# Weight preparation of an adaLN, attention and FFN block: rounding moved from VectorE to ScalarE and POOL, row scales placed between the down transposes

## The chip, the cores and the metric

The kernel runs on one core of a Trainium2 chip. The metric is the device time of the whole kernel in microseconds; lower is better. The kernel before takes 959.3 us (median of 3 runs, 957.78 to 960.17).

Engines: PE is TensorE, DVE is VectorE, ACT is ScalarE, POOL is GpSimd, SP is SyncE, whose queue carries most transfers.

## The reference

4096 tokens of 512 features go through one block. `x` is float32 [128, 32, 512]. Shortened:

```python
# 1. condition: weight + LoRA delta, codebook-rounded per group of 128
delta = lora_B @ lora_A * 0.5
wg = (weight + delta).reshape(512, 4, 128)
normalized = wg / exp(scale_log)
w_eff = cb[searchsorted(mid(cb), normalized)] * scale + delta
y = x @ w_eff.T
# 2. attention over 32 tokens, 32 heads, 8 kv heads, after a layernorm
#    every projection: activations rounded to 8 bit per row,
#    weights ternary: clip(round(w / mean|w|), -1, 1) * mean|w|
x = x + bitlinear(attention(rope(bitlinear(layernorm(y)))), Wo)
# 3. second condition: x @ W.T + 2 * top-2 routed LoRA (8 experts, rank 16)
# 4. FFN, 512 -> 1376 -> 512: rmsnorm, silu(gate) * up, down;
#    activations and weights rounded to 8 bit, weights per output row:
#    ws = max|W[row]| / 127 ; Wq = clip(round(W / ws), -127, 127)
x = x + ffn(cond2(x))
```

## The kernel before

The tokens are 32 tiles of 128, worked on in four slots; each tile goes through 34 stages (`cond`, `norm`, ... `down`, `out`). `ORDER` is a list written out by hand of which slot makes its next stage when, and every engine walks the same list in `rounds(stage)`. All of this comes behind the weight preparation, which is the same program text in every engine's block ahead of `rounds`. PE enters its rounds after `row_ev` 7, `w_eff_ready`, `cast_ready` and the second condition's loads. Mean subtraction of the layernorm is folded into `w_eff` (each row's mean is taken out).

Preparation, in the order in which it runs:

- SP loads the constants (identity, rotation tables, masks, ones), LoRA A and B, the condition weight `wg`, `qkv_w`, `o_w`, two FFN gate/up chunks, then the second condition's weights, and waits.
- PE makes the LoRA product (L859, `delta_mm`). POOL raises e to the scale logarithms (`scale_exp`). DVE builds `diag`, 16 blocks of the identity times a scale column (L575), and PE spreads each scale over all partitions by a product with ones (L868, `bc_mm`). DVE makes `delta`, adds it to `wg`, multiplies by the reciprocal scales to `norm` (L591), builds the second diagonal (L593), takes the smallest absolute of `norm` (L594), selects the codebook's ends (L596 to L598), and asks PE for a transpose of the minimum (L599 to L602): a branch on it decides whether a search of the codebook is needed; here it isn't. Then `quant - norm + norm` (L637, L638), times scale (L641), plus `delta` is `w_eff` (L643). Its row means are taken out (L646 to L649).
- DVE makes the ternary weights: multiply and add a large constant (L664), clamp (L667), subtract the constant to bf16 (L670). Then the rotation tables, the bf16 identity and the expert table.
- FFN gate and up rows come in 11 chunks of 128 rows (two matrices of 512 columns each), in three buffers. Per chunk: DVE takes the largest absolute of each row (L689), the scale (L691) and its reciprocal (L693); ACT multiplies by it and adds the constant (L425); POOL subtracts the constant to bf16 (L349); PE turns eight blocks (L881); ACT copies them to `w_gate` and `w_up` (L432). The next load into a buffer waits for POOL.
- The down weights follow in four chunks of 128 rows and 1376 columns: L689, L462 on ACT, L349, eleven transposes (L897), four copies (L455, L457).
- DVE builds a diagonal of all 22 gate/up scale columns (L711) and of the four down columns (L718). After the last down copy PE spreads them in seven products with ones (L904; two passes each), and DVE copies them from seven banks into `gate_s`, `up_s`, `down_s` (L721).

The first stage of the tokens is `cond`, L924 on PE.

Of the kernel before, what the change touches and what calls it, by code (L numbers as in the profile page):

```python
# [5 lines left out]
def adaln_attn_ffn_kernel(nc, d):  # L6
# [10 lines left out]
    NT, P, D = d["x_tok"].shape  # L17
# [28 lines left out]
    with ctx:  # L46
# [10 lines left out]
        consts = sb("consts", [P, d["consts"].shape[1]])  # L57
# [7 lines left out]
        mask_k, _, _ = const(G), const(HALF), const(NB * P)  # L65
# [24 lines left out]
        col_s = sb("col_s", [P, 2 * FC + KC])  # L90

# [5 lines left out]
        xt = [sb(f"xt{s}", [P, D]) for s in range(SLOTS)]  # L97
        work = [sb(f"work{s}", [P, D]) for s in range(SLOTS)]
# [4 lines left out]
        def carve(t, sizes):  # L103
# [160 lines left out]

        row_parts = [(gate_s, lo, hi) for lo, hi in FCH] + [(up_s, lo, hi) for lo, hi in FCH] + [(down_s, 0, D)]
# [3 lines left out]

        @block.sync  # L270
        def _(sp):
            sp.dma_start(consts[:, :], d["consts"]).then_inc(ld["consts"], 16)
# [22 lines left out]
            sp.wait_ge(w_eff_ready, 1)  # L295
            load_rows(0, 2, P)
            with sp.Fori(1, FC // BUFS) as i:
                for b in range(BUFS):
                    load_rows(i, b, P)
            load_rows(FC // BUFS, 0, P)  # L300
            load_rows(FC // BUFS, 1, FL)
# [16 lines left out]
            sp.wait_ge(delta_mm, 1)  # L318
            rounds(stage)
# [5 lines left out]
        def _(pool):  # L325
# [17 lines left out]
            def to_bf(c, b, dst, src, back=BUFS):  # L343
                pool.wait_ge(f_round, c + 1)
                if not isinstance(c, int) or c >= back:
                    pool.wait_ge(f_T, c - back + 1)
                if not isinstance(c, int):
                    nc.gpsimd.tensor_tensor(pool_tick[:, b:b + 1], neg_half[:, :], neg_half[:, :], ALU.add)
                nc.gpsimd.tensor_scalar(dst, src, 1.0, -MAGIC, ALU.mult, ALU.add).then_inc(f_bf, 1)  # L349

            for b in range(BUFS):
                to_bf(b, b, gu_b[b], gu_f[b])
            with pool.Fori(1, FC // BUFS) as i:
                for b in range(BUFS):
# [49 lines left out]
        def _(act):  # L404
# [32 lines left out]
            for b in range(1, BUFS):  # L437
                round_gu(b, b, P)
                out_gu(b - 1, b - 1, P)
# [667 lines left out]
```

## Time and profile before

| | |
|---|---|
| median of 3 runs | 959.3 us |
| the profiled execution | 960.4 us, its span 958.6 us |
| PE, DVE, ACT, POOL busy | 815.6, 733.5, 506.4, 494.0 us |
| first PE work of the tokens (L924) | at 120.02 us |
| DVE, `norm` to `w_eff` (L591 to L643) | 22.47 to 46.67 us |
| DVE, ternary (L664 to L670) | 51.4 to 60.8 us |
| DVE, scales of the gate/up chunks | 63.3 to 91.4 us |
| down chunks, row scales | 94.4 to 120 us |

The page cuts the span into 40 slices of 24 us; preparation is the first five. The order in time lists each engine's instructions with their start and length; what stands in brackets is the idle time ahead of one and what ended it. The chain follows the work that ended last back from step to step.

### The profile page before, as it was taken

Reading aid. Unit: us, or ns where it says so; the run is one execution under the profiler, and the core shown is the slowest. Engines: PE = TensorE matmul, PEld = TensorE weight load, DVE = VectorE, ACT = ScalarE, POOL = GpSimd, SP = SyncE. Lnnn points to the kernel's source line nnn. Section 1 sums busy time; section 2 is a strip of 40 time slices with the busy share of each in tenths; the row PEclk is TensorE's granted clock in tenths of the full one; section 3 lists DMA queues with packets and bytes.
Section 4 is the critical chain, followed back from the end, with each engine's and each line's share of the span. In section 5 each row is a group of like instructions: output and inputs, shape, how many; then the busy total and the mean of one; then the engine's idle time right before and its main releaser. Section 6 shows DMA issues by size and latency. Waiting matters only on the chain.

```text
span 958.6 us, 19640 instructions
## 1 busy us (share of the span) xinstructions
PE 815.6 (85%) x7717; PEld 444.5 (46%) x7789; DVE 733.5 (77%) x1698; ACT 506.4 (53%) x1001; POOL 494.0 (52%) x517
## 2 busy tenths in 40 slices
PE   5203578999899989999899989998999999998995
PEld 1102335554455445544555455444554455445552
DVE  4897439886888778877977698867877788779874
ACT  2027525565556555654656555655555465555563
POOL 3014234467536753576437743574367635764375
PEclk9755589999999999999999999999999999999998
DMA  9017200001100220012000210011001200130001
GB/s 329 27 54 247 97 1 2 1 1 66 67 2 1 67 67 2 1 46 88 2 2 20 81 35 1 1 67 67 2 1 66 67 2 1 34 99 2 2 4 41
DMA packets 20394, 42.32 MB, mean 44 GB/s; under 512 B 2720, under 2 KB 3264, under 8 KB 19792
## 3 DMA queue, kind: packets, MB, share of 16 engines
q1 hardware_dynamic: 19968, 40.21, 12.1%
q8 instruction: 61, 1.00, 0.4%
q0 software_dynamic: 336, 0.88, 0.4%
q14 instruction: 29, 0.24, 0.1%
HBM read 32.69 MB, written 8.39 MB: 43 GB/s over the span
## 4 chain that ended last, share of the span: by engine, by line
PE 60%; DVE 18%; ACT 9%; POOL 5%; issue 4%; DMA 3%; SPq 0%; POOLq 0%; DVEq 0%; ACTq 0%
PE bank L992 11%; PE bank L924 10%; PE bank L1009 9%; PE bank L912 5%; PE bank L1025 5%; PE bank L969 4%; PE bank L989 3%; PE bank L998 3%; PE bank L950 2%; ACT area L538 2%; PE bank L981 2%; DVE area L830 2%; DMA xT<-in_x_T 2%; DVE area L826 1%; ACT area L541 1%
## 5 line engine op out<-in xcount | busy, mean ns | idle before, releaser
L391 POOL TENSOR_TENSOR area<-area,up_s 128x512 f32<-128x512 f32 (+1 forms) x96 | 111.2, 1162 | 118.4 <-DVE area L826 118.0
L395 POOL TENSOR_TENSOR area<-area 128x512 f32<-128x512 f32 (+1 forms) x96 | 111.0, 1160 | 21.2 <-DVE area L830 17.4
L924 PE MATMUL bank<-w_eff,xT 128*128 128x512 f32 x256 | 115.9, 599 | 2.6 <-DMA xT<-in_x_T 1.7
L992 PE MATMUL bank<-w_c,area 128*128 128x512 f32 x256 | 115.1, 592 | 0.0
L538 ACT ACTIVATE area<-area,small 128x512 f32<-128x512 f32 (+1 forms) x96 | 64.9, 676 | 73.7 <-DVE area L826 73.7
L1009 PE MATMUL bank<-w_up,work_bf 128*128 128x512 bf16 (+1 forms) x376 | 89.9, 357 | 4.2 <-DVE area L830 3.5
L1009 PE MATMUL bank<-w_gate,work_bf 128*128 128x512 bf16 (+1 forms) x360 | 85.0, 356 | 6.4 <-ACT work_bf L534 5.5
L830 DVE SCALAR_TENSOR_TENSOR area<-area,bank 128x512 f32<-128x512 f32 (+1 forms) x96 | 60.5, 630 | 32.8 <-ACT area L538 32.8
L1025 PE MATMUL bank<-w_down,area 128*128 128x512 bf16 (+1 forms) x344 | 80.9, 384 | 5.1 <-ACT area L547 4.7
L826 DVE TENSOR_TENSOR area<-bank,gate_s 128x512 f32<-128x512 f32 (+1 forms) x96 | 60.2, 627 | 31.3 <-PE bank L1009 31.1
L372 POOL TENSOR_TENSOR area<-area 128x640 f32<-128x640 f32 x32 | 49.4, 1543 | 54.7 <-DVE area L748 54.7
L924 PEld LDWEIGHTS bank<-w_eff,xT 128*128 128x128 f32 x256 | 47.1, 190 | 58.6 <-issue 48.6
L541 ACT ACTIVATE area<-area,small 128x1376 f32<-128x1376 f32 x32 | 46.2, 1443 | 45.6 <-DVE small L846 45.6
L992 PEld LDWEIGHTS bank<-w_c,area 128*128 128x128 f32 x256 | 46.4, 190 | 45.8 <-issue 45.8
L375 POOL TENSOR_TENSOR area<-area,mask_h 128x512 f32<-128x512 f32 x32 | 33.3, 1039 | 61.3 <-ACT area L492 61.3
L1009 PEld LDWEIGHTS bank<-w_up,work_bf 128*128 128x128 bf16 x384 | 35.6, 98 | 46.7 <-DVE area L830 13.4
L507 ACT ACTIVATE work<-work,small 128x512 f32<-128x512 f32 x32 | 23.1, 722 | 63.3 <-DVE small L785 63.3
L1025 PEld LDWEIGHTS bank<-w_down,area 128*128 128x128 bf16 (+1 forms) x352 | 33.7, 99 | 44.7 <-ACT area L547 6.0
L369 POOL TENSOR_TENSOR work<-work,ln_b 128x512 f32<-128x512 f32 x32 | 40.8, 1274 | 26.3 <-DVE work L730 26.3
L1009 PEld LDWEIGHTS bank<-w_gate,work_bf 128*128 128x128 bf16 x384 | 34.2, 98 | 39.9 <-issue 10.1
L881 PE MATMUL bank<-ident_bf,x 128*128 128x128 bf16 (+1 forms) x88 | 11.1, 308 | 45.1 <-POOL x L349 45.1
L499 ACT ACTIVATE area<-area 128x512 f32<-128x512 f32 x64 | 38.3, 626 | 19.7 <-DVE area L753 19.7
(191 smaller groups left out, 1865.3 us busy)
## 6 DMA issues: line engine op xcount, KB each, us to landing
xT<-in_x_T SPq DMA_DIRECT2D x32, 256.0 KB, 2.8
xt<-in_x_tok SPq DMA_DIRECT2D x32, 256.0 KB, 3.0
out<-work SPq DMA_DIRECT2D x32, 256.0 KB, 2.0
area<-in_ffn_wd SPq DMA_DIRECT2D x4, 688.0 KB, 7.4
area<-in_ffn_wg SPq DMA_DIRECT2D x10, 256.0 KB, 2.6
area<-in_ffn_wu SPq DMA_DIRECT2D x10, 256.0 KB, 2.9
area<-in_w_qkv SPq DMA_DIRECT2D x1, 1536.0 KB, 15.2
consts<-in_consts SPq DMA_DIRECT2D x1, 1034.0 KB, 5.2
```

Of the source, the lines that this page charges most:

```text
L372: nc.gpsimd.tensor_tensor(rope_c[s], rope_c[s], rope_s[s], ALU.add).then_inc(qk.sem[s], 1)
L391: nc.gpsimd.tensor_tensor(hid_u[s][:, lo:hi], hid_g[s][:, lo:hi], up_s[:, lo:hi], ALU.mult).then_inc(hid_ok.sem[s], 1)
L395: nc.gpsimd.tensor_tensor(hid_u[s][:, lo:hi], hid_u[s][:, lo:hi], hid_t[s][:, lo:hi], ALU.mult).then_inc(hid_ok.sem[s], 1)
L538: A(hid_t[s][:, lo:hi], hid_g[s][:, lo:hi], ACT.Tanh, scale=steps[s][:, 11:12]).then_inc(gu_tanh.sem[s], 1)
L541: A(hid_g[s], hid_u[s], ACT.Copy, scale=q_scale[s][:, 3:4], bias=MAGIC + OFF).then_inc(hq.sem[s], 1)
L826: V.tensor_tensor(hid_g[s][:, lo:hi], B[0][:, 0:hi - lo], gate_s[:, lo:hi], ALU.mult).then_inc(gu_sc.sem[s], 1)
L830: V.scalar_tensor_tensor(hid_t[s][:, lo:hi], hid_t[s][:, lo:hi], 1.0, B[1][:, 0:hi - lo], ALU.add, ALU.mult).then_inc(gu_sc.sem[s], 1)
L912: last = TR(dst[:, i * P:(i + 1) * P], src[:, i * P:(i + 1) * P], idn)
L924: last = MM(B[1][:, :], xT[s][:, c, :], w_eff[:, c, :], start=c == 0, stop=c == KC - 1)
L992: MM(B[0][:, :], x1T[s][:, c, :], w_c2[:, c, 0:D], start=c == 0, stop=False)
L1009: last = MM(B[j][:, 0:hi - lo], work_bf[s][:, c, :], wt[:, c, lo:hi], start=c == 0, stop=c == KC - 1)
L1025: last = MM(B[0][:, :], hid_bf[s][0:n, f, :], w_down[0:n, f, :], start=f == 0, stop=f == FC - 1)
```

## The change

The rounds aren't edited. In preparation:

- **Loads.** LoRA A and B go first, the constants in two parts without the unused columns. The gate/up buffers become four, in the memory of the token tiles `xt` and `work` (now one tensor `xw`); four chunks are loaded at once, the rest as `f_T` (PE's transposes) frees a buffer. The four down loads go between the last gate/up loads. Token loads wait for the eleventh `f_T`.
- **Condition weight.** ACT makes `delta` from PSUM; DVE adds to `wg` in one fused operation per block. The second diagonal goes to POOL (`diag2`), released after DVE's second small operation; PE spreads it right after `norm`. The weight statistics come ahead of the branch. The row mean is summed on ACT and taken out on POOL, after the first down chunk's rounding.
- **Ternary weights.** ACT multiplies by the reciprocal mean (four blocks), POOL makes `min(.,1) + constant` and then `max(., constant - 1) - constant` (four blocks each), after `ste_ok`. ACT scales the rotation tables.
- **FFN chunks.** POOL multiplies by the row's reciprocal and adds the constant (with an offset of 256) in place, in one operation per 512 columns (1376 for down). ACT's rounding and POOL's pass to bf16 are gone: PE turns the low halves of the words, and ACT takes the 256 off as it copies them out as 16-bit integers. The loops are written out.
- **Row scales.** PE makes two of the seven products after each of the first three down chunks, in banks 3 and 7; ACT copies six of them out, DVE the seventh.

```diff
             sp.dma_start(loraA, d["lora_A"]).then_inc(ld["lora"], 16)
             sp.dma_start(loraB, d["lora_B"]).then_inc(ld["lora"], 16)
+            sp.dma_start(consts[:, 0:head], d["consts"][:, 0:head]).then_inc(ld["consts"], 16)
+            sp.dma_start(consts[:, head:], d["consts"][:, head + skip:]).then_inc(ld["consts"], 16)
...
+            def load_rows(c):
+                b, n = c % BUFS, gu_rows[c]
+                if c >= BUFS:
+                    sp.wait_ge(f_T, c - BUFS + 1)
                 for j, name in enumerate(("ffn_wg", "ffn_wu")):
...
+                    sp.dma_start(gu_f[b][0:n, j * D:(j + 1) * D], d[name][c, 0:n, :]).then_inc(ld_f[b], 16)
+            for c in range(BUFS):
+                load_rows(c)
...
-            sp.wait_ge(w_eff_ready, 1)
...
-            sp.wait_ge(cast_ready, 1)
-            for c in range(KC):
-                sp.dma_start(d_f[c], d["ffn_wd"][c]).then_inc(ld_d[c], 16)
+            for c in range(BUFS, FC):
+                load_rows(c)
+                q = c - (FC - KC)
+                if q >= 0:
+                    if q < 2:
+                        sp.wait_ge(w_eff_mid, 1)
+                    else:
+                        sp.wait_ge(cast_ready, 4)
+                    sp.dma_start(d_f[q], d["ffn_wd"][q]).then_inc(ld_d[q], 16)
...
             sp.wait_ge(delta_mm, 1)
+            sp.wait_ge(f_T, FC)
...
+            pool.wait_ge(ld["consts"], 32)
+            pool.wait_ge(prep, 2)
+            nc.gpsimd.tensor_tensor(diag2.rearrange("p (j n) -> p j n", n=P), rows(ident, KC * KC),
+                                    cols(sl[:, 0:KC * KC], P), ALU.mult).then_inc(diag2_ok, 1)
+            pool.wait_ge(ste_ok, 1)
+            for j, (src, _) in enumerate(ternary):
+                pool.wait_ge(tern_scale, j + 1)
+                nc.gpsimd.tensor_scalar(src, src, 1.0, MAGIC, ALU.min, ALU.add).then_inc(tern_round, 1)
+            for j, (src, dst) in enumerate(ternary):
+                pool.wait_ge(tern_round, j + 1)
+                nc.gpsimd.tensor_scalar(dst, src, MAGIC - 1.0, -MAGIC, ALU.max, ALU.add).then_inc(cast_ready, 1)
+            for c, n in enumerate(gu_rows):
+                pool.wait_ge(f_scale, c + 1)
+                for j in range(2):
+                    r = gu_f[c % BUFS][0:n, j * D:(j + 1) * D]
+                    last = nc.gpsimd.tensor_scalar(r, r, rec_s[0:n, j * FC + c:j * FC + c + 1], MAGIC + OFF, ALU.mult, ALU.add)
+                last.then_inc(f_round, 1)
             for c in range(KC):
-                to_bf(FC + c, c % 2, d_b[c % 2], d_f[c], 2)
+                pool.wait_ge(f_scale, FC + c + 1)
+                nc.gpsimd.tensor_scalar(d_f[c], d_f[c], rec_s[:, 2 * FC + c:2 * FC + c + 1], MAGIC + OFF, ALU.mult, ALU.add).then_inc(f_round, 1)
+                if c == 0:
+                    pool.wait_ge(w_mean_ok, 4)
+                    for i in range(KC):
+                        last = nc.gpsimd.tensor_scalar(w_eff[:, i, :], w_eff[:, i, :], w_mean[:, i:i + 1], 1.0, ALU.add, ALU.mult)
+                    last.then_inc(w_eff_ready, 1)
...
+            act.wait_ge(delta_mm, 1)
+            for c in range(KC):
+                A(delta[:, c * D:(c + 1) * D], psum[c][:, :], ACT.Copy, scale=0.5).then_inc(delta_ok, 1)
...
+            act.wait_ge(w_stats, 1)
+            for j, (src, _) in enumerate(ternary):
+                A(src, src, ACT.Copy, scale=wrecip[:, j:j + 1]).then_inc(tern_scale, 1)
+            for tab in (cos_t, sin_t):
+                A(tab[:, 0:D], tab[:, 0:D], ACT.Copy, scale=wmean[:, 0:1])
+                last = A(tab[:, D:QK], tab[:, D:QK], ACT.Copy, scale=wmean[:, 1:2])
+            last.then_inc(tabs_ok, 1)
+            act.wait_ge(w_eff_mid, 1)
+            for c in range(KC):
+                A(norm[:, c * D:(c + 1) * D], w_eff[:, c, :], ACT.Copy, scale=-1.0 / D, accum_out=w_mean[:, c:c + 1]).then_inc(w_mean_ok, 1)
...
+            def out_rows(r):
+                dst, lo, hi = row_parts[r]
+                act.wait_ge(row_mm, r + 1)
+                A(dst[:, lo:hi], psum[ROW_BANKS[r % 2]][:, 0:hi - lo], ACT.Copy, scale=0.5 if dst is gate_s else 1.0).then_inc(row_ev, 1)
...
+                if c < KC - 1:
+                    out_rows(2 * c)
+                    out_rows(2 * c + 1)
...
             dve.wait_ge(delta_mm, 1)
+            dve.wait_ge(ld["w"], 16)
             for c in range(KC):
-                last = V.tensor_scalar(delta[:, c * D:(c + 1) * D], psum[c][:, :], 0.5, None, ALU.mult)
+                dve.wait_ge(delta_ok, c + 1)
+                part = wg[:, c * D:(c + 1) * D]
+                last = V.scalar_tensor_tensor(part, psum[c][:, :], 0.5, part, ALU.mult, ALU.add)
             step(last)
-            dve.wait_ge(ld["w"], 16)
-            step(V.tensor_tensor(wg, wg, delta, ALU.add))
             dve.wait_ge(bc_mm, 1)
             for c in range(KC):
                 last = V.tensor_tensor(norm[:, c * D:(c + 1) * D], wg[:, c * D:(c + 1) * D], psum[4 + c][:, :], ALU.mult)
-            step(last)
-            V.tensor_tensor(diag3, rows(ident, KC * KC), cols(sl[:, 0:KC * KC], P), ALU.mult).then_inc(diag_ok, 1)
+            last.then_inc(norm_ok, 1)
+            dve.wait_ge(norm_ok, 1)
             step(V.tensor_reduce(cell[:, 0:1], norm, AX.X, ALU.min, apply_absolute_value=True))
...
             nc.vector.tensor_copy(cell[:, 1:2], cell[:, 0:1]).then_inc(near_col, 1)
+            V.tensor_copy(ident_bf[:, :], ident).then_inc(ident_ok, 1)
+            dve.wait_ge(abs_tot, 1)
+            for j, n in enumerate((D * D, D * KV, D * KV, D * D)):
+                last = V.tensor_scalar(wmean[:, j:j + 1], psum[3][:, j:j + 1], 1.0 / n, 1e-5, ALU.mult, ALU.max)
+            step(last)
+            V.reciprocal(wrecip[:, :], wmean[:, :]).then_inc(w_stats, 1)
...
+            V.tensor_tensor(quant, quant, norm, ALU.add).then_inc(ste_ok, 1)
+            dve.wait_ge(ste_ok, 1)
...
+            for c, n in enumerate(gu_rows):
+                dve.wait_ge(ld_f[c % BUFS], 32 * (c // BUFS + 1))
+                scales(c, gu_f[c % BUFS][0:n, :].rearrange("p (j n) -> p j n", j=2), gu_cols[0:n, :, c], gu_recs[0:n, :, c])
...
+            dve.wait_ge(w_mean_ok, 4)
             for c in range(KC):
-                b = (FC + c) % BUFS
                 dve.wait_ge(ld_d[c], 16)
-                dve.wait_ge(f_round, FC + c - 2)
-                scales(FC + c, d_f[c], col_s[:, 2 * FC + c:2 * FC + c + 1], f_rec[b][:, 0:1])
-            dve.wait_ge(row_step, 2 * FC + 2 * KC)
+                o = 2 * FC + c
+                scales(FC + c, d_f[c], col_s[:, o:o + 1], rec_s[:, o:o + 1])
+                if c == 0:
+                    V.tensor_tensor(dg[:, 0:2 * FC, :], rows(ident, 2 * FC), cols(col_s[:, 0:2 * FC], P), ALU.mult).then_inc(rows_diag, 1)
             V.tensor_tensor(dg[:, 2 * FC:NCH, :], rows(ident, KC), cols(col_s[:, 2 * FC:NCH], P), ALU.mult).then_inc(rows_diag, 1)
-            for r, (dst, lo, hi) in enumerate(row_parts):
-                dve.wait_ge(row_mm, r + 1)
-                V.tensor_scalar(dst[:, lo:hi], psum[r % 8][:, 0:hi - lo], 0.5 if dst is gate_s else 1.0, None, ALU.mult).then_inc(row_ev, 1)
...
+            dve.wait_ge(row_mm, len(row_parts))
+            V.tensor_copy(down_s[:, :], psum[ROW_BANKS[0]][:, 0:D]).then_inc(row_ev, 1)
             dve.wait_ge(row_ev, len(row_parts))
+            dve.wait_ge(tabs_ok, 1)
...
+            pe.wait_ge(diag_ok, 1)
+            for g in range(KC):
+                last = MM(psum[4 + g][:, :], ones, diag[:, g * D:(g + 1) * D], start=True, stop=True)
+            last.then_inc(bc_mm, 1)
+            pe.wait_ge(norm_ok, 1)
+            pe.wait_ge(diag2_ok, 1)
+            for g in range(KC):
+                last = MM(psum[4 + g][:, :], ones, diag2[:, g * D:(g + 1) * D], start=True, stop=True)
+            last.then_inc(bc_mm, 1)
             pe.wait_ge(abs_sum, 4)
             MM(psum[3][:, 0:4], ones, wabs[:, :], start=True, stop=True).then_inc(abs_tot, 1)
+            pe.wait_ge(near_col, 1)
+            TR(psum[0][0:1, 0:P], cell[:, 1:2], ident).then_inc(near_row, 1)
...
+            def scale_rows(r):
+                dst, lo, hi = row_parts[r]
+                pe.wait_ge(rows_diag, 2 if dst is down_s else 1)
+                if r >= 2:
+                    pe.wait_ge(row_ev, r - 1)
+                o = first[id(dst)] * P + lo
+                MM(psum[ROW_BANKS[r % 2]][:, 0:hi - lo], ones, scale_diag[:, o:o + hi - lo], start=True, stop=True).then_inc(row_mm, 1)
             for c in range(KC):
-                pe.wait_ge(f_bf, FC + c + 1)
+                pe.wait_ge(f_round, FC + c + 1)
                 pe.wait_ge(f_ev, FC + max(c - 1, 0))
+                src = low_half(d_f[c])
                 for f in range(FC):
...
-                    last = TR(dst[0:n, (f % 4) * P:(f % 4 + 1) * P], d_b[c % 2][:, f * P:f * P + n], ident_bf[:, :])
+                    last = TR(dst[0:n, (f % 4) * P:(f % 4 + 1) * P], src[:, f * P:f * P + n], ident_bf[:, :])
                 last.then_inc(f_T, 1)
+                if c < KC - 1:
+                    scale_rows(2 * c)
+                    scale_rows(2 * c + 1)
+            scale_rows(len(row_parts) - 1)
             pe.wait_ge(f_ev, FC + KC)
```

## Rows read from the trace of the kernel before

**Rows 1.** Busy time by stretch (start:end, length, busy us (count), PEclk, DMA share, GB/s)

```profile
120.00:958.60 838.60, 772.46 (x7544) 420.76 (x7616) 650.20 (x1568) 463.17 (x928) 467.02 (x480) 0.99 0.09 29
```

**Rows 2.** Chain that ended last, in order of time (start, us, what)

```profile
9.54 7.19 PE bank L859 x8
...
16.73 5.65 PE bank L868 x8
...
110.75 8.49 PE bank L904 x14
...
120.02 3.72 PE bank L924 x8
```

**Rows 3.** DVE in order of time (start, us, instruction, [idle before <-releaser]), first part

```profile
9.97 0.18 DVE L571 TENSOR_TENSOR sl<-sl 128x16 f32<-128x16 f32 x1
...
10.47 2.29 DVE L575 TENSOR_TENSOR area<-consts,sl 128x2048 f32<-128x2048 f32 x1
...
24.99 2.29 DVE L593 TENSOR_TENSOR area<-consts,sl 128x2048 f32<-128x2048 f32 x1
...
35.19 0.28 DVE L601 TENSOR_REDUCE cell<-bank 1x1 f32<-1x128 f32 x1 [0.56 <-PE bank L866]
...
37.22 2.29 DVE L637 TENSOR_TENSOR area<-area 128x2048 f32<-128x2048 f32 x1 [1.57 <-issue]
...
41.87 2.48 DVE L641 TENSOR_TENSOR area<-area,bank 128x512 f32<-128x512 f32 x4
...
44.38 2.29 DVE L643 TENSOR_TENSOR w_eff<-area 128x2048 f32<-128x2048 f32 x1
```

**Rows 4.** DVE in order of time, chunk scales and the large diagonal

```profile
70.95 1.22 DVE L689 TENSOR_REDUCE f_col<-area 128x2 f32<-128x1024 f32 x1 [1.56 <-DMA area<-in_ffn_wu]
...
74.55 0.81 DVE L691 TENSOR_SCALAR f_col<-f_col 128x2 f32<-128x2 f32 x1
...
75.39 0.17 DVE L693 RECIPROCAL f_rec<-f_col 128x2 f32<-128x2 f32 x1
...
91.43 3.09 DVE L711 TENSOR_TENSOR area<-consts,col_s 128x2816 f32<-128x2816 f32 x1
...
96.32 1.58 DVE L689 TENSOR_REDUCE col_s<-area 128x1 f32<-128x1376 f32 x1
```

**Rows 5.** POOL in order of time

```profile
74.29 1.04 POOL L349 TENSOR_SCALAR x<-area 128x1024 bf16<-128x1024 f32 x1
...
92.78 2.64 POOL L349 TENSOR_SCALAR x<-area 96x1024 bf16<-96x1024 f32 x1 [1.67 <-ACT area L425]
...
97.96 1.34 POOL L349 TENSOR_SCALAR area<-area 128x1376 bf16<-128x1376 f32 x1 [2.54 <-ACT area L462]
...
138.38 1.04 POOL L375 TENSOR_TENSOR area<-area,mask_h 128x512 f32<-128x512 f32 x1 [1.66 <-ACT area L492]
...
142.65 1.53 POOL L372 TENSOR_TENSOR area<-area 128x640 f32<-128x640 f32 x1 [3.23 <-DVE area L748]
```

**Rows 6.** ACT in order of time

```profile
18.27 1.91 ACT L411 ACTIVATE w_up<-area 128x2048 f32<-128x2048 f32 x1 [16.25 <-DMA area<-in_w_qkv]
...
106.45 1.36 ACT L455 ACTIVATE w_down<-bank 128x512 bf16<-128x512 bf16 x3
```

**Rows 7.** SP's queue in order of time

```profile
67.65 0.35 SPq L285 DMA_DIRECT2D area<-in_ffn_wg  x1
...
75.50 0.33 SPq L285 DMA_DIRECT2D area<-in_ffn_wg  x1
```

**Rows 8.** PE in order of time

```profile
78.41 1.03 PE L881 MATMUL bank<-ident_bf,x 128*128 128x128 bf16 x8 [1.91 <-POOL x L349]
...
105.06 1.35 PE L897 MATMUL bank<-ident_bf,area 128*128 128x128 bf16 x11 [2.27 <-POOL area L349]
```

**Rows 9.** Busy time by stretch, during the scale-row matmuls

```profile
112.00:114.00 2.00, 2.00 (x3) 0.77 (x3) 0.69 (x1) 0.00 (x0) 0.00 (x0) 0.50 0.00 0
...
116.00:118.00 2.00, 2.00 (x6) 0.85 (x5) 1.14 (x3) 0.00 (x0) 0.00 (x0) 0.92 0.00 0
```

More of the change, by code:

```diff
@@ L96, in adaln_attn_ffn_kernel @@
         xT = [sb(f"xT{s}", [P, KC, P]) for s in range(SLOTS)]
-        xt = [sb(f"xt{s}", [P, D]) for s in range(SLOTS)]
-        work = [sb(f"work{s}", [P, D]) for s in range(SLOTS)]
+        xw = [sb(f"xw{s}", [P, 2 * D]) for s in range(SLOTS)]
+        xt = [v[:, 0:D] for v in xw]
+        work = [v[:, D:2 * D] for v in xw]
         work_bf = [sb(f"work_bf{s}", [P, KC, P], bf16) for s in range(SLOTS)]
@@ L418, in _ @@
             A(spare, o_w, ACT.Abs, accum_out=wabs[:, 3:4]).then_inc(abs_sum, 1)
-            def round_gu(c, b, n):
-                act.wait_ge(f_scale, c + 1)
-                for j in range(2):
-                    r = gu_f[b][0:n, j * D:(j + 1) * D]
-                    last = A(r, r, ACT.Copy, scale=f_rec[b][0:n, j:j + 1], bias=MAGIC)
-                last.then_inc(f_round, 1)
-            def out_gu(c, b, n):
+            act.wait_ge(w_stats, 1)
+            for j, (src, _) in enumerate(ternary):
+                A(src, src, ACT.Copy, scale=wrecip[:, j:j + 1]).then_inc(tern_scale, 1)
@@ L436, in _ @@
-            act.wait_ge(abs_sum, 4)
-            for b in range(1, BUFS):
-                round_gu(b, b, P)
-                out_gu(b - 1, b - 1, P)
-            with act.Fori(1, FC // BUFS) as i:
-                for b in range(BUFS):
-                    round_gu(BUFS * i + b, b, P)
-                    out_gu(BUFS * i + (b - 1), (b - 1) % BUFS, P)
-            round_gu(FC - 2, 0, P)
-            out_gu(FC - 3, BUFS - 1, P)
-            round_gu(FC - 1, 1, FL)
-            out_gu(FC - 2, 0, P)
@@ L637, in _ @@
             step(V.tensor_tensor(quant, quant, norm, ALU.subtract))
-            step(V.tensor_tensor(quant, quant, norm, ALU.add))
+            V.tensor_tensor(quant, quant, norm, ALU.add).then_inc(ste_ok, 1)
+            dve.wait_ge(ste_ok, 1)
             dve.wait_ge(bc_mm, 2)
@@ L643, in _ @@
             V.tensor_tensor(w_eff.rearrange("p c o -> p (c o)"), quant, delta, ALU.add).then_inc(w_eff_mid, 1)
-            dve.wait_ge(w_eff_mid, 1)
-            step(V.tensor_reduce(w_mean[:, :], w_eff[:, :, :], AX.X, ALU.add))
-            step(V.tensor_scalar(w_mean[:, :], w_mean[:, :], 1.0 / D, None, ALU.mult))
-            for c in range(KC):
-                last = V.tensor_scalar(w_eff[:, c, :], w_eff[:, c, :], w_mean[:, c:c + 1], None, ALU.subtract)
-            last.then_inc(w_eff_ready, 1)
@@ L676, in _ @@
[L676 to L684 removed]
             gu_cols = col_s[:, 0:2 * FC].rearrange("p (j c) -> p j c", j=2)
+            gu_recs = rec_s[:, 0:2 * FC].rearrange("p (j c) -> p j c", j=2)
@@ L703, in _ @@
-            with dve.Fori(1, FC // BUFS) as i:
-                for b in range(BUFS):
-                    scales_gu(i, b, P)
-            scales_gu(FC // BUFS, 0, P)
-            scales_gu(FC // BUFS, 1, FL)
+            for c, n in enumerate(gu_rows):
+                dve.wait_ge(ld_f[c % BUFS], 32 * (c // BUFS + 1))
+                scales(c, gu_f[c % BUFS][0:n, :].rearrange("p (j n) -> p j n", j=2), gu_cols[0:n, :, c], gu_recs[0:n, :, c])
             dg = scale_diag.rearrange("p (j n) -> p j n", n=P)
-            dve.wait_ge(col_ok, FC)
@@ L860, in _ @@
             last.then_inc(delta_mm, 1)
-            dg = diag
-            for n in range(2):
-                pe.wait_ge(diag_ok, n + 1)
-                if n:
-                    pe.wait_ge(near_col, 1)
-                    TR(psum[0][0:1, 0:P], cell[:, 1:2], ident).then_inc(near_row, 1)
-                for g in range(KC):
-                    last = MM(psum[4 + g][:, :], ones, dg[:, g * D:(g + 1) * D], start=True, stop=True)
-                last.then_inc(bc_mm, 1)
+            pe.wait_ge(diag_ok, 1)
@@ L879, in turn_gu @@
                     dst = psum[2 * b + j][:, 0:256].bitcast(bf16)
                     for i in range(KC):
-                        last = TR(dst[:, i * P:i * P + n], gu_b[b][0:n, j * D + i * P:j * D + (i + 1) * P], ident_bf[0:n, 0:n])
+                        last = TR(dst[:, i * P:i * P + n], src[:, i * P:(i + 1) * P], ident_bf[0:n, 0:n])
                 last.then_inc(f_T, 1)
-            for b in range(BUFS):
-                turn_gu(b, b, P)
-            with pe.Fori(1, FC // BUFS) as i:
-                for b in range(BUFS):
-                    turn_gu(BUFS * i + b, b, P)
```

157 lines of the change are left out of this document (45 added, 112 removed).

## The prediction, made before the changed kernel was run

> **What bounds the kernel now.** I read the page first, then the busy time of the engines by stage, then the chain of waits up to 150 us, then the order in time of DVE, ACT, POOL, PE and SP's queue up to 130 us. By stage [rows 1], everything behind 120 us is one steady mixture of the 34 stages in which PE is busy 772 of 838.6 us; the change edits no line of it. The order in time up to there shows no full engine but hand-overs: a load, DVE, ACT, POOL, PE, then the next load. The chain [rows 2] shows that weight preparation is all ahead of the first matmul of the token work, L924 at 120.02: PE enters its rounds only after the last row-scale evacuation. So a microsecond taken out of preparation's end comes out of the kernel, and the question is when L924 starts.
>
> **Preparation up to w_eff.** The LoRA inputs are queued ahead of the constants, so the delta products (7.2 us [rows 2]) start near 4.5 us (my estimate; bounds: 4 and the present 9.5) and end near 11.7. This isn't what comes last: the broadcast products also need diag. DVE still makes its two short operations (the second ends at 10.15 [rows 3]) and a reciprocal, and would start diag, 2.29 us, at 10.47. New: POOL makes diag2 (128x2048, two SBUF inputs), released by the same second operation, so at about 10.2. No POOL row has that size; by the broadcast form of 512 columns (1.04) it is 4 x 1.04 = 4.2 us, by the plain 640 form (1.53) 4.9 [rows 5]; I take 4.4. Can it run beside diag? At 74.29 POOL starts a 1.04 us operation and a DVE scale of two columns that starts at 74.55 lasts 0.81 instead of 0.17, to the moment POOL ends [rows 4, 5]. At 92.78 POOL starts while DVE builds a diagonal (91.43 to 94.52) and lasts 2.64, to 1 us behind DVE's end. So one of the two waits for the other's whole instruction, whoever is first; I call what they share the port. The SBUF page of the Trainium skill ("Who interferes with whom") says the same of a DVE instruction with two SBUF inputs; by it, too, this is a loss of the whole POOL instruction. I take POOL first, by 0.2 us: diag then ends at 10.2 + 4.4 + 2.3 = 16.9 instead of 12.8.
>
> The broadcast products take 5.65 us [rows 2]: 16.9 + 5.6 = 22.5, where today they end at 16.73 + 5.65 = 22.4. ACT's delta copies and the fused add are done by 20.5 (four PSUM operations are 2.5 us, L641 [rows 3]). norm ends at 25.0, where it ends today. Behind it the second diag (2.3, L593) is gone. From its end (27.28) to the branch's first operation (35.19) are 7.9 us, minimum, comparisons and add: they stay, and the small weight statistics put ahead of the branch add some 0.4: 33.3. PE's second broadcast (25.1 to 31) and the sum of absolutes (to 32) come just in time. The branch to the first subtraction costs 2.0 (35.19 to 37.22 [rows 3]); two 2.3 us operations (L637's form) end at 40.0 (ste_ok), the PSUM multiply at 42.4, the last add at 44.8 if the port is free.
>
> **Ternary rounding.** DVE gives up its three passes. ACT scales two 2048 and two 512 blocks (1.91 for 2048, L411 [rows 6]; 5 us) from 33.3 to 38.3 and then the tables; POOL waits for ste_ok anyway. POOL does two passes from ste_ok. POOL's one-input price: 1.04 for 1024 and 1.34 for 1376 columns [rows 5] is 0.85 ns a column plus 0.17 us; 2048 is 1.9, 512 is 0.6, a pass 5.0, both 10.0. DVE's last add (two SBUF inputs, 2.3, L643) meets it and slips in between: w_eff at 45.3, POOL done at 40.0 + 10.0 + 2.3 + gaps = 53.0; say 53.5. DVE's mean correction behind w_eff (done at 46.7 today, L643) goes too: ACT sums (four of 512 columns, under 3 us at the rate of L411, by 48.5), POOL subtracts later.
>
> **FFN chunks.** DVE scales chunks 0 to 3 (loaded long before) during 45.3 to 53: 1.22 + 0.17 + 0.17 and gaps, 1.65 each, plus waits on POOL's ternary operations. POOL's rounding with a per-partition scalar has no row. Low bound (I see nothing that would make it cheaper than the streamed form): the one-input price, 0.6 per 512, 1.2 per chunk; high bound: the two-input price, 2.4 ns a column (L372 [rows 5]). I take the low one, as the operation streams one tensor. Today a buffer is issued at 67.65 and again at 75.50 [rows 7]: 7.85 us over three buffers, 2.6 a chunk. The new cycle: load 3.3 (67.65 to 70.95), DVE 1.65, POOL 1.2, PE 1.03 [rows 8] with hand-offs 0.3 = 7.5 over four buffers, 1.9 a chunk; DVE alone is 1.65 to 1.9 with small port waits; ACT's two evacuations are under that. Chunk 0 is rounded at 54.7, turned at 55.8, chunk 4 is in DVE at 59.2, and seven chunks of 1.9 end at 72.5 (today 91.4).
>
> **Down chunks and row scales.** DVE: first down chunk 1.9 (L689 [rows 4]) to 74.4, then the 2816-column diagonal, 3.1, to 77.5. POOL's rounding of chunk 0 starts into it and waits, as at 92.78: 78.9. The w_eff subtraction (4 x 0.6) is queued there too: 81.3; chunks 1 to 3 at 82.7, 84.1, 85.4. DVE's three other chunks end at 83.2, ahead of them. PE from 79.0: four times 11 transposes at 1.35 [rows 8] and seven scale rows. Today's 8.5 us for the rows run at the low level up to 116 and at the high one behind it [rows 9]: a pass of 512 columns is 7.19 / 8, less its start, 0.86 low (L859) and 3.72 / 8, 0.43 to 0.46 high (L924) [rows 2], a 512 row of two passes 1.7 or 0.85, and the 3264 columns of all seven 10.9 or 5.5. Together PE's work is 5.4 + 10.9 = 16.3 all low, 10.9 all high. As PE has no long gap from 79 on, I take a rise after the third or fourth row: the last transposes are done near 90.4, the last row at 91.4, ACT's last evacuation (1.36 in L455 [rows 6] and a short rest) at 92.8. PE starts L924 at 93.2. With the clock low throughout it is 96.
>
> **The sum.** 120.0 - 93.2 = 26.8 us. The profiled execution took 960.4 (span 958.6 and 1.8 around it), so 933.6; the median of the runs is 1.1 lower: **932.5 us**. The 838.6 us of rounds I leave alone: token loads come after the last gate/up transposes (about 74) and land within 10 us, ahead of 93.
>
> **Rivals.**
> *No port collision at diag* (DVE first, or both at once): diag at 12.8, norm at 20.5, all later steps 4.5 us earlier, since ste_ok is the release of everything: 928. For it: the margin is only 0.2 us, and no row shows two two-input operations meeting. Against: every one-input meeting in the trace costs a full wait.
> *POOL's scalar form at the two-input price*: 2.46 a chunk, so POOL bounds: 53.5 + 11 x 2.46 = 80.6, then four down chunks of 3.3 and the subtraction 4.9 make 98.7, PE and ACT add 3: L924 at 101.8, 18 us gained, 941. For it: no row of the form; against: one streamed tensor.
> *DVE starved of the port*: w_eff's add waits until POOL's ternary passes end (52.8 instead of 45.3), chunk 0 is 1 us later, and each scale waits a 0.6 us rounding in seven chunks: 5 us more, 937.5.
> *Slower than before*: POOL rounds so slowly that it is later than today's chain. Behind 53.5 it has 18,800 columns (22 x 512, 4 x 1376, 4 x 512), and 63.5 us until 117, where a 3 us tail reaches today's 120: it decides at 3.4 ns a column, and 3.7 gives 965. For it: only the single 16-column power operation is dearer per column; against: L372 has 2.4 with two inputs.
> The GPSIMD Engine Reference of the Trainium skill (section 4.1) tells the reader to keep elementwise work on VectorE, about twice as fast for two inputs and near equal for one; rows 5 bear out both, 2.4 against 0.85 ns. The first half is the diag2 loss, the second my low bound.
> *The change is hidden anyway*: excluded but for errors, since the chain runs through preparation alone.
>
> **Chances.** Forecast 0.45 (929.5 to 936), no collision 0.2, starved port 0.14, dear scalar form 0.16, slower 0.03, nothing gained 0.02. The range takes the first four with their own spread, of the clock (3 us) and the load start: 924 to 943. Above 0.3%, about what a measurement can tell, faster holds 0.95, same 0.02, slower 0.03.
>
> **What would show it.** Right: L924 of the new kernel at 93; DVE's diag lasting about 6.5 us beside POOL's diag2 of 4.4; POOL busy without a gap from 40 to 53; gate/up chunks every 1.9 us; the first down rounding lasting 4.5 beside the large diagonal; rounds of 838 us. Wrong: 512-column roundings above 0.8 us, a w_eff add that ends past 50, or rounds that start in another order and are longer than 840.

## The result, and the profile of the changed kernel

The changed kernel takes 957.4 us (median of 20 runs, 954.8 to 959.9), the kernel before 959.4, measured in turn with it: ratio 0.9972, interval 0.996 to 0.9984. The forecast was 932.5 with a range of 924 to 943. The gain is clear of the noise, but at 2 to 3 us it is about a tenth of the 26.8 us expected.

By stretch (columns as in [rows 1]), behind 120 us and around the scale-row matmuls:

```profile
120.00:955.20 835.20, 768.83 (x7537) 419.01 (x7607) 650.21 (x1568) 463.70 (x928) 467.94 (x480) 0.99 0.09 29
...
106.00:108.00 2.00, 2.00 (x4) 0.97 (x4) 1.93 (x4) 1.58 (x5) 2.00 (x4) 0.50 1.03 379
108.00:110.00 2.00, 2.00 (x14) 0.76 (x13) 1.93 (x4) 0.96 (x2) 2.00 (x2) 0.67 0.14 52
110.00:112.00 2.00, 2.00 (x17) 1.22 (x15) 1.97 (x3) 1.98 (x7) 1.98 (x2) 1.00 0.00 0
```

The chain of the changed kernel, in order of time (start, us, what), shows where preparation went:

```profile
9.88 5.59 DVE area L586
...
15.52 6.22 PE bank L836 x8
...
38.99 17.94 POOL area L359 x4
...
57.00 7.08 POOL w_qkv L362
64.08 0.08 issue
64.16 1.92 POOL w_qkv L362
66.08 0.08 issue
66.16 1.92 POOL w_qkv L362
68.08 0.08 issue
68.16 7.08 POOL w_o L362
...
75.34 4.06 POOL xw L368 x6
...
116.58 3.69 PE bank L904 x8
```

L904 here is what L924 was: the first matmul of the tokens starts at 116.58, 3.4 us earlier than at 120.02 [rows 2]. The span is 3.4 us shorter (955.2 against 958.6), so the rounds take 838.6 us in both. From 38.99 to 75.24 the chain is eight POOL instructions, the ternary rounding: 36.3 us, where the forecast had 10. The same in POOL's order of time, with the other new forms:

```profile
9.71 3.61 POOL L353 TENSOR_TENSOR w_down<-consts,sl 128x2048 f32<-128x2048 f32 x1 [0.85 <-DVE sl L582]
...
38.99 7.10 POOL L359 TENSOR_SCALAR area<-area 128x2048 f32<-128x2048 f32 x1 [25.68 <-DVE area L656]
46.08 1.91 POOL L359 TENSOR_SCALAR area<-area 128x512 f32<-128x512 f32 x1
...
82.85 1.36 POOL L368 TENSOR_SCALAR xw<-xw,rec_s 128x512 f32<-128x512 f32 x2 [2.12 <-DVE rec_s L673]
...
100.50 4.18 POOL L372 TENSOR_SCALAR area<-area,rec_s 128x1376 f32<-128x1376 f32 x1 [0.53 <-DVE rec_s L673]
```

2048 columns with min and add take 7.1 us and 512 take 1.91: 3.4 ns a column and 0.2 us, four times the 0.85 ns of mult and add in [rows 5]. The rounding with a per-partition factor, which was the open price, is 0.69 per 512 columns. DVE beside it:

```profile
9.88 5.58 DVE L586 TENSOR_TENSOR area<-consts,sl 128x2048 f32<-128x2048 f32 x1
...
41.45 4.21 DVE L662 TENSOR_TENSOR w_eff<-area 128x2048 f32<-128x2048 f32 x1
...
46.82 0.17 DVE L671 TENSOR_SCALAR col_s<-col_s 128x2 f32<-128x2 f32 x1
...
49.95 7.00 DVE L671 TENSOR_SCALAR col_s<-col_s 128x2 f32<-128x2 f32 x1
...
81.13 1.22 DVE L669 TENSOR_REDUCE col_s<-xw 128x2 f32<-128x1024 f32 x1 [16.82 <-DMA xw<-in_ffn_wu]
...
87.33 1.20 DVE L669 TENSOR_REDUCE col_s<-xw 128x2 f32<-128x1024 f32 x1
...
96.90 1.22 DVE L669 TENSOR_REDUCE col_s<-xw 96x2 f32<-96x1024 f32 x1 [2.02 <-DMA xw<-in_ffn_wu]
```

A scale of two columns waits 7 us for POOL; it costs nothing here, since POOL is late anyway. The 16.82 us ahead of L669 at 81.13 are put down to a load, but SP issued that load only once POOL's first chunk was rounded and turned, and the idle time belongs to POOL. SP's queue:

```profile
77.89 0.33 SPq L294 DMA_DIRECT2D xw<-in_ffn_wg  x1
```

### The profile page after: what moved, and what is told of

Same layout as the page of the kernel before. It is cut to its first block, busy times and chain, and to the rows that moved or that the text cites. A ratio compares the mean times of both kernels' runs of the same rounds, so it can differ in the third digit from the quotient of the medians.

```text
span 955.2 us, 19508 instructions
## 1 busy us (share of the span) xinstructions
PE 813.2 (85%) x7717; PEld 442.4 (46%) x7789; DVE 725.5 (76%) x1657; ACT 502.5 (53%) x1001; POOL 541.6 (57%) x535
## 4 chain that ended last, share of the span: by engine, by line
PE 57%; DVE 17%; ACT 9%; POOL 9%; DMA 4%; issue 3%; SPq 0%; POOLq 0%; DVEq 0%
PE bank L972 10%; PE bank L904 10%; PE bank L989 9%; PE bank L892 5%; PE bank L949 4%; PE bank L1005 4%; PE bank L978 3%; PE bank L969 3%; PE bank L961 2%; ACT area L548 2%; PE bank L930 2%; DMA xT<-in_x_T 2%; POOL area L359 2%; DVE area L803 2%; DVE area L799 1%
## 5 line engine op out<-in xcount | busy, mean ns | idle before, releaser
L904 PE MATMUL bank<-w_eff,xT 128*128 128x512 f32 x256 | 115.8, 598 | 2.6 <-DMA xT<-in_x_T 1.4
L799 DVE TENSOR_TENSOR area<-bank,gate_s 128x512 f32<-128x512 f32 (+1 forms) x96 | 60.2, 628 | 31.3 <-PE bank L989 31.2
L904 PEld LDWEIGHTS bank<-w_eff,xT 128*128 128x128 f32 x256 | 47.1, 190 | 58.6 <-issue 48.9
L858 PE MATMUL bank<-ident_bf,xw 128*128 128x128 bf16 (+1 forms) x88 | 11.1, 307 | 57.6 <-POOL xw L368 57.6
L517 ACT ACTIVATE xw<-xw,small 128x512 f32<-128x512 f32 x32 | 23.1, 723 | 63.3 <-DVE small L758 63.3
L387 POOL TENSOR_TENSOR xw<-xw,ln_b 128x512 f32<-128x512 f32 x32 | 40.7, 1272 | 26.4 <-DVE xw L703 26.4
L416 POOL TENSOR_TENSOR xw<-xw,x 128x512 f32<-128x512 f32 x32 | 40.8, 1275 | 15.3 <-DVE xw L822 15.3
```

The source lines that it names most:

```text
L799: V.tensor_tensor(hid_g[s][:, lo:hi], B[0][:, 0:hi - lo], gate_s[:, lo:hi], ALU.mult).then_inc(gu_sc.sem[s], 1)
L904: last = MM(B[1][:, :], xT[s][:, c, :], w_eff[:, c, :], start=c == 0, stop=c == KC - 1)
```

## The experiments

Each ratio is to the kernel before on the same chip; "start" is the first token matmul in the profiled run. Two things vary from run to run without an edit. DVE's diag begins between 9.54 and 10.35 us in the versions of the changed kernel, which moves a start by up to 0.8 us. The rounds behind the start take 837.4 to 841.1 us: in e5 they took 837.4, with a granted clock of 0.93 in their first 25 us, in e6 840.7, with 0.73.

| run | time us | ratio (interval) | start us |
|---|---|---|---|
| the changed kernel | 957.4 | 0.9972 (0.996 to 0.9984) | 116.6 |
| e1, mult for min and max | 933.7 | 0.9723 (0.9699 to 0.9747) | 92.0 |
| e2, flat blocks, one run | 957.6 | | 117.2 |
| e3, price list, one run | 990.7 | | 147.8 |
| e4, ternary on DVE | 937.2 | 0.9757 (0.9724 to 0.9789) | 97.2 |
| e5, fast pairs | 936.0 | 0.9745 (0.9725 to 0.9765) | 93.7 |
| e6, diag2 after diag | 931.2 | 0.9692 (0.9667 to 0.9717) | 89.1 |
| e7, gaps used | 929.9 | 0.9673 (0.9652 to 0.9695) | 88.5 |
| e8, split ternary | 926.6 | 0.9653 (0.9628 to 0.9677) | 86.6 |
| e9, down chunk first | 924.6 | 0.9631 (0.9618 to 0.9644) | 83.3 |
| e10, max in the kernel before | 980.1 | 1.021 (1.0195 to 1.0226) | 139.2 |

**e1, multiplications in place of min and max.** The theory: these operations are dear on POOL. The rivals: the blocked shape, or DVE's hold on what the two share.

```diff
-tensor_scalar(src, src, 1.0, MAGIC, ALU.min, ALU.add)
+tensor_scalar(src, src, 1.0, MAGIC, ALU.mult, ALU.add)
-tensor_scalar(dst, src, MAGIC - 1.0, -MAGIC, ALU.max, ALU.add)
+tensor_scalar(dst, src, 1.0, -MAGIC, ALU.mult, ALU.add)
```

> The changed kernel with one edit: in POOL's two ternary passes min and max are replaced by a multiplication by 1.0, shapes and counts kept; the clamp to -1..1 is left out. Theory A (the operations min and max are what is dear on POOL, 3.4 ns a column against 0.85): the eight operations take 10 us instead of 37, POOL is free near 50 instead of 75.3, L924 starts near 92 instead of 116.6, time 932 to 935. Theory B (the shape is dear: four blocks of 512 read with a stride, 2048 columns, in place): nothing moves, 957. Theory C (POOL's passes are long because VectorE holds the port meanwhile): they keep most of their length, 950 or more.

933.7 us. POOL in e1:

```profile
38.30 6.97 POOL L359 TENSOR_SCALAR area<-area 128x2048 f32<-128x2048 f32 x4 [25.32 <-DVE area L656]
45.24 3.06 POOL L362 TENSOR_SCALAR w_qkv<-area 128x2048 bf16<-128x2048 f32 x3
48.27 1.90 POOL L362 TENSOR_SCALAR w_o<-area 128x2048 bf16<-128x2048 f32 x1
50.15 5.38 POOL L368 TENSOR_SCALAR xw<-xw,rec_s 128x512 f32<-128x512 f32 x8
```

The eight operations take 11.9 us instead of 36.3, and the start falls by 24.6. That they take 1.9 more than the 10 expected is one block of 2048 columns, 3.93 us long, which began during DVE's `w_eff` add. Counts, shapes, buffers and waits are the same: the arithmetic is the cause. The clamp is left out here, so the weights' values differ too; e5 keeps them.

**e2, the same rounding over flat tensors**: one operation of 3072 columns and one of 2048 a pass, min and max kept.

```diff
-for j, (src, _) in enumerate(ternary):   # 2048, 512, 512, 2048 in blocks
+for j, (src, _) in enumerate(flat):      # 3072, 2048 contiguous
```

> The changed kernel with POOL's ternary passes made over flat, contiguous tensors: one operation of 3072 and one of 2048 columns a pass instead of four blocked ones; min and max stay, result the same. Theory A (min and max are dear): 10.5 and 7.1 us an operation, 35 us in all, time 955 to 958. Theory B (the blocked shape is dear): 2.8 and 1.9 us an operation, time near 932.

957.6 us; POOL in e2:

```profile
56.98 10.53 POOL L363 TENSOR_SCALAR w_qkv<-area 128x3072 bf16<-128x3072 f32 x1
67.59 7.07 POOL L363 TENSOR_SCALAR w_o<-area 128x2048 bf16<-128x2048 f32 x1
```

DVE in e2, its `w_eff` add beside POOL's first operation (39.31 to 49.8):

```profile
41.69 7.73 DVE L663 TENSOR_TENSOR w_eff<-area 128x2048 f32<-128x2048 f32 x1
```

The price per column stays; the shape is out.

**e3, a price list on POOL**: twelve operations on a tensor of their own, behind the ternary passes.

```diff
+for p0, p1, q0, q1 in ((1.0, 2.0, ALU.mult, ALU.add), (1.0, 2.0, ALU.min, ALU.add), ...):
+    tensor_scalar(trial[:, :], trial[:, :], p0, p1, q0, q1)
```

> The changed kernel with twelve more POOL operations behind the ternary passes, on a tensor of their own (960 columns, two-input ones 480), each waiting for the one before: mult+add, min+add, max+add, mult+min, min+max, min alone, mult alone, mult+add with a per-partition factor, min+add with a per-partition bound, is_gt+mult, then two-input mult and add. Theory A: each with a min or max 3.4 us (3.4 ns a column and 0.2), mult+add 1.0, mult alone 1.0, with a per-partition factor 1.1, two-input ones 1.2; a comparison I do not know, 1.0 to 3.4. Theory B (the length comes from the ternary blocks' shape): all of them 1.0 to 1.2. The time of the whole rises by their sum, some 25 us by A, 12 by B.

POOL in e3: the first (mult+add), the second (min+add), the fifth (min+max), the sixth (min alone), the eighth and the ninth (per-partition operand with mult+add, with min+add), and the tenth (is_gt+mult):

```profile
76.21 0.99 POOL L385 TENSOR_SCALAR trial<-trial 128x960 f32<-128x960 f32 x1
77.28 3.42 POOL L385 TENSOR_SCALAR trial<-trial 128x960 f32<-128x960 f32 x1
...
87.79 0.99 POOL L385 TENSOR_SCALAR trial<-trial 128x960 f32<-128x960 f32 x1
88.86 2.62 POOL L383 TENSOR_SCALAR trial<-trial 128x960 f32<-128x960 f32 x1
...
94.27 1.06 POOL L385 TENSOR_SCALAR trial<-trial,one 128x960 f32<-128x960 f32 x1
95.43 3.50 POOL L385 TENSOR_SCALAR trial<-trial,one 128x960 f32<-128x960 f32 x1
...
99.02 3.45 POOL L385 TENSOR_SCALAR trial<-trial 128x960 f32<-128x960 f32 x1
```

Max+add is 3.42 and mult+min 3.43 too; mult alone is 2.62 like min alone; the two-input ones, 480 columns, are 1.19 each, as expected. So it isn't min or max as such, as my expectation had it: min+max together cost 0.99, and a lone multiplication costs 2.6 times a multiplication with an addition. Some pairs are fast (mult+add, min+max, and add+mult by the changed kernel's L376, 2.71 us for four of 512), the rest is 2.5 to 3.4 ns a column over a fixed 0.2 us (2.62 and 3.42 for 960). The whole kernel rose by 33 us, where 25 were expected; the list itself is 30 of them (75.2 to 105.1 in POOL's order of time), and the start came 31.3 later.

**e4, the ternary part alone put back on DVE**, three passes behind w_eff.

```diff
-A(src, src, ACT.Copy, scale=wrecip[:, j:j + 1]).then_inc(tern_scale, 1)
-(POOL: both ternary passes)
+(DVE: multiply and add, clamp, subtract, as L664 to L670 before)
```

> The changed kernel with the ternary rounding alone put back on VectorE as before (three passes of four operations, 9.4 us), behind w_eff; ScalarE's four scale operations are gone. Theory A: w_eff ends at 43.8 (no port meeting), the chunk scales start at 53.2, POOL rounds its first chunk at 55 instead of 75.3, L924 starts near 96.5, time 937. Rival (the rest of the change, POOL's rounding with a per-partition factor and the port meetings, costs what the ternary move seemed to cost): 950 or more. If the ternary part is all that is wrong, e1 and this one differ by 9 us less what POOL's 10 us cost there, so by 0 to 5 us.

937.2, as expected (937), start 97.2. The other parts of the change are worth 2.4%, 23 us, by themselves, which rules out that POOL's rounding or the port meetings ate the gain.

**e5, other pairs for the same result.**

```diff
-A(src, src, ACT.Copy, scale=wrecip[:, j:j + 1])
+A(src, src, ACT.Copy, scale=wrecip[:, j:j + 1], bias=MAGIC)
-tensor_scalar(src, src, 1.0, MAGIC, ALU.min, ALU.add)
+tensor_scalar(src, src, MAGIC + 1.0, MAGIC - 1.0, ALU.min, ALU.max)
-tensor_scalar(dst, src, MAGIC - 1.0, -MAGIC, ALU.max, ALU.add)
+tensor_scalar(dst, src, 1.0, -MAGIC, ALU.mult, ALU.add)
```

> The changed kernel, result the same, with the ternary steps paired otherwise: ScalarE's scaling adds the large constant (so it rounds), POOL clamps with the pair min+max, then takes the constant off with mult+add to bf16. By the price list of the run before (960 columns: mult+add 0.99 us, min+max 0.99, min+add and max+add 3.42) both pairs are fast: the eight operations take 10 us instead of 37, as in the run with multiplications, and the time is 933.5 (ratio 0.972). Rival (only mult+add was fast in place, min+max in the list met constant data and is dear on weights): pass one 18 us, time 942.

936.0, where 933.5 was expected and the rival had 942; e1's interval overlaps. With the instruction count of the changed kernel and its result this is 21 us less, on real weights. POOL in e5, the min+max pass:

```profile
39.16 7.18 POOL L359 TENSOR_SCALAR area<-area 128x2048 f32<-128x2048 f32 x4 [25.54 <-DVE area L656]
```

**e6, diag2 behind diag** (on e5).

```diff
-pool.wait_ge(prep, 2)
+pool.wait_ge(diag_ok, 1)
```

> The fast-pair version with one more edit: POOL's diag2 waits until VectorE's diag is done instead of starting 0.2 us ahead of it. If the meeting of the two costs what the forecast said: diag lasts 2.3 instead of 5.6 us, the first broadcast starts 3.3 us earlier and norm 3 to 3.8 us earlier, and everything behind with it, 930 (0.3% to 0.4% below the version without the edit). If w_cond's load or something else then comes last: nothing, 933.5.

DVE in e6:

```profile
9.54 2.29 DVE L586 TENSOR_TENSOR area<-consts,sl 128x2048 f32<-128x2048 f32 x1
...
12.44 3.22 DVE L592 TENSOR_SCALAR cbk<-cbk,cbx 128x128 f32<-128x128 f32 x1
...
18.21 2.48 DVE L603 TENSOR_TENSOR area<-area,bank 128x512 f32<-128x512 f32 x4
```

diag is back at 2.29 and norm starts at 18.2 instead of 22.0 in e5. The meeting moved to a codebook scale (3.22 instead of 0.29), where the broadcast hides all but 0.3 us of it (it ends at 17.88). Of the 3.8 us at norm, 0.65 come from diag itself beginning earlier (9.54 against 10.19), which the edit doesn't touch: 3.1 are the meeting's. The start is 4.7 us earlier; the other 0.9 arise behind POOL's first chunk, and no run here settles how. The ratio falls from 0.9745 to 0.9692, more than the 0.3 to 0.4% expected, and the intervals don't overlap.

**e7, two moves into gaps** (on e6): down loads 0 and 1 right behind `w_eff_mid`, the mean taken out of w_eff behind POOL's fourth chunk.

```diff
+sp.wait_ge(w_eff_mid, 1)   # then d_f[0], d_f[1], ahead of chunk 4
-if c == 0:                 # POOL, down chunks
+if c == BUFS - 1:          # POOL, gate/up chunks
```

> The version before, with two moves: the first two down loads are issued as soon as w_eff is made, instead of between the last gate/up loads, and POOL takes the row mean out of w_eff behind its fourth chunk, where it waited for a load, instead of behind the first down chunk. If the late chunks are late by the transfers (chunk 10 took 4.0 us after chunk 9 where 1.7 is what VectorE and POOL need) 2 to 3 us come from there, and up to 2.7 from the tail: 925 to 927. If the tail is held by the large diagonal and PE instead: 928.

A miss: 929.9, 1.3 below e6 with overlapping intervals. The last chunk is late all the same (POOL waits 4.03 us ahead of it, 2.90 in e6): its load, issued at 63.25, lands at 69.7, behind down load 2 in the queue. And the subtraction wasn't what held the tail: from the last chunk's scale to the start it is 18.8 us, 19.3 in e6. Diag began 0.76 later than in e6, so the start, 0.6 earlier, understates the two moves: some 1.3 us.

**e8, no ternary work on POOL** (on e7): ACT rounds, DVE clamps behind chunk 3, ACT takes the constant off.

```diff
+(DVE, behind chunk 3) tensor_scalar(src, src, MAGIC + 1.0, MAGIC - 1.0, ALU.min, ALU.max)
+(ACT, behind its fourth copies) A(dst, src, ACT.Copy, bias=-MAGIC)
-(POOL: both passes)
```

> The version before, with POOL's ternary work taken away altogether: ScalarE scales and rounds, VectorE clamps behind its fourth chunk (3 us, in a wait for a load), ScalarE takes the constant off behind its fourth pair of copies (5 us). POOL then rounds the first chunk as soon as it is scaled (about 42 instead of 46.5): 4 to 5 us less, 921 to 923. Rival (VectorE's clamp and ScalarE's copies now delay chunk 4 and its buffers): 0 to 2 us less.

926.6: the time is 3.3 less, between the expectation (4 to 5) and the rival (0 to 2), with overlapping intervals; the start is 1.9 earlier, as the rival had it. POOL does round chunk 0 at 42.6 instead of 48.3. Of these 5.7 us 2.4 go where its fourth chunk meets DVE's clamp (3.72 instead of 1.36), and 1.0 because the first four chunks now come as DVE scales them, one every 1.68 us, where in e7 they lay ready and took 1.35 each. The last chunk keeps 2.7 (68.7 instead of 71.4), and 0.8 of these go on PE: the first two scale rows, in e7 and in e8:

```profile
78.89 2.57 PE bank L870 x4
...
76.21 3.35 PE bank L871 x4
```

The granted clock was 0.92 from 80 to 82 in e7 and 0.69 from 78 to 80 in e8: it rose 1.4 us into the rows in e7, and 3 us into them in e8.

**e9, the first down chunk ahead of the last gate/up chunk** (on e8), in every engine's order.

```diff
+plan = gate/up 0 to 9, down 0, gate/up 10, down 1 to 3
```

> The split-ternary version with the first down chunk worked on ahead of the last gate/up chunk in every engine (its load is there; VectorE waits 3 to 5 us for the last chunk's transfer), so that POOL's first down rounding no longer meets VectorE's large diagonal, where it took 4.2 us instead of 1.4. The last gate/up chunk's scale is then followed by the diagonal at once: the tail from that scale to L924 shortens by the down scale, 1.9 us, and by part of the 2.8 us of the meeting (the last gate/up rounding, 1.4 us, now meets the diagonal, but PE needs only the diagonal for its rows): 3 to 4 us less than without the edit, 922.5 to 923.5. Rival (the tail is held by PE, ACT and the later down chunks): 0 to 1 us.

POOL in e9:

```profile
65.53 1.41 POOL L368 TENSOR_SCALAR area<-area,rec_s 128x1376 f32<-128x1376 f32 x1 [0.51 <-DVE rec_s L675]
67.82 4.12 POOL L365 TENSOR_SCALAR xw<-xw,rec_s 96x512 f32<-96x512 f32 x2 [0.88 <-DVE rec_s L675]
```

The down rounding is 1.41 instead of 4.17, the meeting with the large diagonal falls on the last gate/up chunk, and the start is 3.3 us earlier. Of this 0.8 is diag beginning earlier (9.54 against 10.35), without the edit's doing. From the last gate/up scale to the start it is 17.2 us instead of 19.6: 2.4 us, less than the 3 to 4 expected and more than the rival's 0 to 1. 924.6 us is the best version: 3.7% below the kernel before. Against e8 the intervals overlap; the start, not the time, shows this last step.

**e10, the dear pair in the kernel before.**

```diff
-tensor_scalar(dst, src, 1.0, -MAGIC, ALU.mult, ALU.add)
+tensor_scalar(dst, src, MAGIC - 1024.0, -MAGIC, ALU.max, ALU.add)
```

> The kernel before with one edit: POOL's pass to bf16 uses max+add (the maximum with a number below all data, then the constant off) instead of mult+add; same result, same count and shapes. If the pair is what is dear: 1024 columns take 0.2 + 3.4 = 3.6 us instead of 1.04, 1376 take 4.9 instead of 1.34; POOL then bounds the chunks at 3.7 to 3.9 us instead of 2.6, 11 times, and the four down chunks at 4.9 instead of 2.1 to 3.6: 18 to 24 us more, 978 to 984. Rival (the price belongs to the ternary blocks of the changed kernel): 959.

980.1, as expected. POOL in e10, where [rows 5] have 1.04:

```profile
80.56 3.62 POOL L349 TENSOR_SCALAR x<-area 128x1024 bf16<-128x1024 f32 x1
```

One changed pair in an untouched kernel costs 20 us; the price belongs to the pair, not to the ternary stage.

## Why the prediction was wrong

**The step that failed** is one term: "POOL's one-input price: 1.04 for 1024 and 1.34 for 1376 columns [rows 5] is 0.85 ns a column plus 0.17 us", applied to both ternary passes, 10 us. Those rows are mult+add; the passes are min+add and max+add, 3.4 ns a column, 36.3 us. I gave POOL's per-partition form bounds from both sides because it had no row, and gave the ternary passes none, though they had no row either. Even the two-input price as an upper end, 2.4 ns, would have been too low. Shown by e1, e5 and e10 in both directions. POOL's first chunk was forecast for 53.5 and came at 75.3: 21.8 of the 23.4 us by which the start was missed. The term itself was 26.3 too small; `ste_ok` came 1.0 earlier, and 3.4 of the 3.5 us set aside for DVE's add and gaps weren't needed. None of the forecast's signs of being wrong appeared (512-column roundings 0.69, the `w_eff` add over at 45.7, rounds of 838.6): the fault was in a term that it had no doubt of. The rival "dear scalar form" had the right kind of fault at the wrong instruction.

**What else the terms measured:**
- w_eff's stretch: ste_ok forecast 40.0, measured 38.9. diag2 lasted 3.6 against 4.4, diag 5.58 against 6.5, the broadcast 6.2 against 5.6. That POOL comes first and DVE waits was right, and e6 shows that it cost 3.1 us at norm. The page "SBUF — State Buffer" of the Trainium skill ("Who interferes with whom") has the waiting engine blocked until the other's instruction ends; diag agrees (diag2 ends at 13.32, and 2.29 more is 15.6, measured 15.46).
- The w_eff add met a POOL instruction of 7.1 us and did neither of the things I had considered: it lasted 4.21 and ended at 45.66, ahead of POOL's end at 46.1. By the same rule of that page it would have ended at 48.4; the measurement decides. In e2, beside an instruction of 3072 columns, it lasted 7.73 and ended at 49.4, again 0.4 ahead of POOL's end. In e1, beside the cheap pair, it slipped in between two blocks as forecast (40.76 to 43.52). What the dear pair does differently stays open.
- POOL's per-partition rounding: 0.60 forecast, 0.69 measured, 2 us more over 22 of them, most of it hidden by the loads.
- The chunk cycle: 1.9 forecast; from the fifth to the eleventh chunk's scale it was (96.90 - 81.13) / 6 = 2.6. The loads of the down chunks stand in the same queue, and I had left them out of the cycle: 4 us. The first three steps, to chunks whose loads were issued ahead of all of them, took 2.07 each (81.13 to 87.33), the last three 3.19.
- The tail from the last gate/up scale to the start: 20.7 forecast, 18.1 measured. The down rounding met the diagonal as said (4.18 against 4.5), and PE's granted clock rose at about 109, near the end of the second scale row, earlier than I took it: the stretches above have 0.50 from 106, 0.67 from 108 and 1.00 from 110. From PE's first down transpose to the last row it was 11.0 us against 12.4, and from there to the start 0.9 against 1.8. The tail gives back 2.6 of the chunks' 4 us; that the two offset each other, and that e1's start (92.0) is so near the forecast's (93.2), is partly luck.
- The rounds: 838.6 in both profiled runs, as said.

The forecast drew a bound from section 4.1 of the GPSIMD Engine Reference of the Trainium skill, one-input work near VectorE's rate. The measurement decides here: 0.8 to 1.0 ns holds for three pairs of operations, and min+add, max+add, mult+min, is_gt+mult and lone operations are at 2.5 to 3.4.

## What to carry to other kernels

Price a POOL instruction by a row with the same pair of operations, not only the same shape: if there is none, the term is unknown and its upper bound has to lie above the dearest form seen. Fused constants can be paired otherwise for the same result, as (x + c) clamped by min+max and then mult+add here, which took 21 us off. A move to an engine with time to spare is worth what it saves only where that engine isn't then the one that all others wait for.

## What the runs showed of the hardware

- POOL, 128x960 float32 in place: mult+add 0.99 us, min+max 0.99, mult+add with a per-partition factor 1.06; min+add, max+add, mult+min, is_gt+mult 3.4; mult or min alone 2.62. The forecast had one price for them all.
- DVE's two-column scales waited for POOL's whole instruction in some meetings (7.00 at 49.95, ending with POOL's) and not in others (0.17 at 46.82, 0.26 at 48.34, both while POOL was at work). Those that waited met blocks of 2048 columns, those that didn't met blocks of 512. What decides this stays open; it was not on the path.
